# Two LoRA layers folded into one weight: the sums of U b0 moved from M3 and M7 to M3, M4 and M6

### Which function is being tuned?

```python
def L0(x, ids, W0, bias0, A0, B0):                  # x: (8 x 512 tokens, 2048), rank 16
    A, B = A0[ids], B0[ids]
    return x @ W0.T + bias0 + (x @ A.T) @ B.T       # by batch row
def L1(x, ids, W1, bias1, A1, B1):
    A, B = A1[ids], B1[ids]
    return x @ W1.T + bias1 + ((x @ A) @ B) * 2.0
x = x + L0(x, itok_B_6_15, ...)
x = x + L1(x, itok_B_0_23, ...)
```

### What does the change do?

Before, each of the slots of M3 and of M7 in a pre-pass has one `scale_c`: in M3 the two blocks with th = 1, in M7 the two with th = 0. Now a table `C_ADD` names for each pre-pass four groups of eight: the block, the product and the slots. In pass 0 they are (1, 1) in M5, slots 8 to 15; (0, 1) in M3, every other slot; (0, 0) in M4, slots 8 to 15; (1, 0) in M6, slots 1 to 8. Pass 1 has (0, 1) in M3, (1, 1) in M4, slots 0 to 7, and the last two as in pass 0. The turn of the second half of `c_acc` goes from slot 6 of M6 to slot 11. The waits of the loads that overwrite a block of U follow the new order, and one is new, ahead of the loads of block (1, 0) in M3.

```diff
-        C_TURN_AT = ((M7, 2), (M6, 6))
+        C_ADD = [((1, 1), M5, tuple(range(8, 16))), ((0, 1), M3, tuple(range(0, 16, 2))),
+                 ((0, 0), M4, tuple(range(8, 16))), ((1, 0), M6, tuple(range(1, 9)))], [
+                 ((0, 1), M3, tuple(range(0, 16, 2))), ((1, 1), M4, tuple(range(0, 8))),
+                 ((0, 0), M4, tuple(range(8, 16))), ((1, 0), M6, tuple(range(1, 9)))]
+        C_TURN_AT = ((M7, 2), (M6, 11))
+
+        def scale_at(g):
+
+            q, j = divmod(g, STEPS)
+            pl, i = divmod(q, NPROD)
+            for n, (_, at, slots) in enumerate(C_ADD[pl] if pl < PRE else ()):
+                if at == i and j in slots:
+                    return (pl * 4 + n) * KH + slots.index(j)
+            return None
...
                 if pl + 1 < NPL and i in (M7, M6) and j == 2:
                     sp.wait_ge(x_summed, n_sums(q) + KH)
                     if pl < PRE:
-                        sp.wait_ge(c_scaled, (pl * 2 + (1 if i == M7 else 2)) * KT)
+                        sp.wait_ge(c_scaled, (pl * 4 + (2 if i == M7 else 3)) * KH)
...
+                if pl > 0 and i == M3 and j == 0:
+                    sp.wait_ge(c_scaled, min(pl, PRE) * 2 * KT)
                 if pl > 0 and i == M3 and j % 2 == 0:
                     load_x(pl, 1, 0, j // 2)
...
             def scale_c(n):
 
                 pl, r = divmod(n, 2 * KT)
-                second, tile = divmod(r, KT)
-                th = 1 - second
-                half, k = divmod(tile, KH)
-                if tile == 0:
+                second, first = r // KT, r % KT == 0
+                (half, th), _, _ = C_ADD[pl][r // KH]
+                k = r % KH
+                tile = half * KH + k
+                if first:
...
-                if pl < PRE and i in (M3, M7):
-                    scale_c(pl * 2 * KT + (0 if i == M3 else KT) + j)
+                if (n := scale_at(g)) is not None:
+                    scale_c(n)
                 if pl < PRE and (i, j) in C_TURN_AT:
                     c_reduce(pl * 2 + C_TURN_AT.index((i, j)))
```

### What does the profiler show before the change?

The page is one execution under the profiler, slowest core; times in us unless marked ns, Lnnn a source line. Parts: engine busy times, 40 slices in busy tenths (PEclk is TensorE's granted clock), DMA queues, the critical chain, the costliest instruction groups (busy, mean ns, idle before and its releaser), DMA issues.

```text
span 2143.3 us, 27962 instructions
## 1 busy us (share of the span) xinstructions
PE 2077.1 (97%) x9388; PEld 1715.2 (80%) x9388; DVE 1594.9 (74%) x2177; ACT 737.2 (34%) x1298; POOL 708.3 (33%) x506
## 2 busy tenths in 40 slices
PE   4999899999999999999999999999999999999999
PEld 4887687778788878888887888888888887888887
DVE  3677767967776887687877686877776886777876
ACT  4663223233322323333333333333333333333332
POOL 1133303444121545041444140544130544221443
PEclk9999999999999999999999999999999999999999
DMA  9895838796755798564798564789574688564676
GB/s 233 261 337 156 246 113 235 214 299 205 213 165 163 213 280 271 151 203 140 214 284 292 147 222 125 212 270 314 150 221 118 214 261 303 158 218 123 210 217 197
DMA packets 322298, 459.08 MB, mean 214 GB/s; under 512 B 28012, under 2 KB 135532, under 8 KB 321644
## 3 DMA queue, kind: packets, MB, share of 16 engines
q1 hardware_dynamic: 255084, 334.59, 50.9%
q10 hardware_dynamic: 67072, 122.71, 19.1%
HBM read 383.80 MB, written 74.45 MB: 214 GB/s over the span
## 4 chain that ended last, share of the span: by engine, by line
PE 76%; DVE 12%; DMA 5%; issue 3%; SPq 2%; ACT 1%; ACTq 0%; POOL 0%; DVEq 0%
PE acc L1436 22%; PE acc L1438 22%; PE acc L1437 22%; DVE w_lo L990 4%; DVE c_acc L1096 2%; PE h_acc L1366 2%; PE h_acc L1362 2%; DVE xop_lo L1015 2%; DVE c_out L1166 2%; DVE x_sum L1005 2%; PE acc L1376 1%; DMA b_raw<-pb_t 1%; DMA w_raw<-v_t 1%; PE acc L1321 1%; PE acc L1306 1%
## 5 line engine op out<-in xcount | busy, mean ns | idle before, releaser
L1436 PE MATMUL acc<-xop_hi,w_hi 128*128 128x512 f32 x2688 | 1061.0, 395 | 34.4 <-DVE w_lo L990 30.3
L791 POOL TENSOR_TENSOR w_raw<-w_raw,w_second 128x512 f32<-128x512 f32 x464 | 655.6, 1415 | 1272.0 <-DMA w_second<-wc_t 504.8
L1437 PE MATMUL acc<-xop_hi,w_lo 128*128 128x512 f32 x2688 | 1050.4, 391 | 0.0
L1438 PE MATMUL acc<-xop_lo,w_hi 128*128 128x512 f32 x2688 | 1050.1, 391 | 0.0
L990 DVE TENSOR_TENSOR w_lo<-w_raw,w_hi 128x512 fp32r<-128x512 f32 x672 | 595.9, 890 | 386.5 <-ACT w_hi L828 383.0
L828 ACT ACTIVATE w_hi<-w_raw 128x512 fp32r<-128x512 f32 x672 | 424.0, 631 | 1169.7 <-PE acc L1438 976.7
L1436 PEld LDWEIGHTS acc<-xop_hi,w_hi 128*128 128x128 f32 x2688 | 506.9, 189 | 153.5 <-DVE w_lo L990 46.9
L1438 PEld LDWEIGHTS acc<-xop_lo,w_hi 128*128 128x128 f32 x2688 | 507.1, 189 | 106.7
L1437 PEld LDWEIGHTS acc<-xop_hi,w_lo 128*128 128x128 f32 x2688 | 507.3, 189 | 101.6
L1005 DVE TENSOR_TENSOR x_sum<-x_in 128x512 f32<-128x512 f32 x240 | 222.6, 939 | 0.1
L1166 DVE TENSOR_TENSOR c_out<-acc,c_out 128x512 f32<-128x512 f32 x304 | 201.9, 681 | 7.8 <-PE acc L1376 6.2
(11 more groups left out here) (90 smaller groups left out, 890.6 us busy)
## 6 DMA issues: line engine op xcount, KB each, us to landing
w_raw<-wc_t SPq DMA_DIRECT2D x448, 256.0 KB, 3.9
w_second<-wc_t ACTq DMA_DIRECT2D x320, 256.0 KB, 4.4
w_raw<-v_t SPq DMA_DIRECT2D x208, 256.0 KB, 4.0
w_second<-v_t ACTq DMA_DIRECT2D x144, 256.0 KB, 4.4
x_in<-x_t SPq DMA_DIRECT2D x128, 256.0 KB, 6.3
out_t<-c_out SPq DMA_DIRECT2D x128, 256.0 KB, 5.3
w_part<-w_t SPq DMA_DIRECT2D x32, 512.0 KB, 6.8
x_in<-w_t SPq DMA_DIRECT2D x64, 256.0 KB, 6.1
```

The lines of the kernel that those rows point to most:

```text
L791: nc.gpsimd.tensor_tensor(w_raw[:, r, :], w_raw[:, r, :], w_second[:, n % RAW2, :], ALU.add if sign > 0 else ALU.subtract).then_inc(w_summ ...
L1436: nc.tensor.matmul(bank[:, :], wh, xh, start=(k == 0), stop=False)
L1437: nc.tensor.matmul(bank[:, :], wl, xh, start=False, stop=False)
L1438: mm = nc.tensor.matmul(bank[:, :], wh, xl, start=False, stop=end)
```

### How long did it take before?

| | before |
|---|---|
| median of 3 runs | 2145.63 us (2142.97 to 2145.74) |
| the profiled execution | 2145.09 us, span 2143.3 us |
| TensorE busy | 2077.1 us, 97% |
| VectorE busy | 1594.9 us, 74% |
| ScalarE busy | 737.2 us, 34% |
| GpSimd busy | 708.3 us, 33% |
| the chain that ended last | PE 76%, DVE 12%, DMA 5%, issue 3%, SyncE's queue 2% |

### What happened to the run time?

About level: a run takes 0.39% less time than it did.

| | before | after |
|---|---|---|
| median | 2145.23 us (20 runs) | 2136.03 us (20 runs) |
| ratio to before | | 0.9961 (0.9948 to 0.9974) |
| the profiled execution | 2145.09 us | 2134.01 us |
| span of the trace | 2143.3 us | 2132.3 us |
| TensorE's waits for w_lo, 150 to 830 us | 24.5 us, 17 times | 13.4 us, 13 times |

9.2 us faster, 0.4%. In the two traces the third pass reaches its M3 at 870.3 us before and at 858.1 after; from there on the new kernel takes 1.1 us more (1273.05 and 1274.13 us). So the change of time lies in the two pre-passes and the first product behind them.

The account below looks back on a forecast made before the run. TensorE was taken to bound the kernel. Gains of 3.5 to 4 us in M7, 3 us in the first M3 and 0.5 us in the second pass, less 2 us given back, made about -5.5 us: 2140 us, range 2133 to 2147.

Parts of the forecast that it names:

- the other terms: Outside M7: 3 us gained in the first M3, 0.5 us in the second pass, 2 us given back for M4 and M5.
- The gain of M7: M7 of both pre-passes: without its 16 sums not bound by VectorE; of 7.8 us lost, 3.5 to 4 us gained.
- The halving for DMA: M7: DMA at 0.85, 0.97 right after, so a faster M7 meets transfers sooner; half of 7.8 us counted.
- M3 of the first pass: First M3, losing 11.5 us: eight sums fewer let VectorE lie further ahead, q_half's wait stays; 3 us gained.
- give back 2 us: M4 and first M5's tail: new sums meet evictions and x's sums in M4's same half, crowded M5 tail; 2 us lost.
- M3 of the second pass: M3 of pass 1, with eight sums fewer: 0.5 us gained.

### Why was the prediction right?

The forecast was 2140 us (2133 to 2147) with 0.54 for faster by over 0.2%; measured were 2136.03 us, 0.39% faster. The direction was right, and so was M7 as a place of gain; the sizes of the terms were off in both directions. That the sum came within 4 us is in part luck: M7 was taken for less than a third of what it gave, and the other terms, forecast at 1.5 us of gain together, came to about 1 us of loss.

**Main cause.** M7's 16 sums kept VectorE full (49.04 of 49.3 us in pass 0), so that its lead over TensorE was spent and the weight splits came late, in M7 of pass 0 and at the start of M6 in both passes. With the sums out of M7, M7 and the first five steps of M6 went from 64.7 and 63.6 us to 57.7 and 57.6, 13.0 us in all, and all four traces of kernels with M7 relieved and no operation added show 57.6 to 58.2 us there. With 16 padding operations of the same form put into M7 of the changed kernel, whose results nothing reads and nothing waits for, the stretches took 63.1 and 62.8 us and the kernel 2148.3 us, 1.0018 of the time before (0.9999 to 1.0038; the changed kernel 0.9948 to 0.9974). So it is VectorE's time in M7, and not the waits of the loads or the place of the turn. With M7's sums alone moved and M3 as before these stretches had the whole gain (57.8 and 57.6 us), but the median of the kernel was only 4.9 us below that of before (0.9974, 0.9954 to 0.9994); with M3's alone moved it was 0.8 us below (0.999, 0.9969 to 1.0011). What took the rest of the gain in the first of these two isn't shown; its interval overlaps that of the whole change.

**The gain of M7 was mis-sized: 3.5 to 4 us were taken, 13.0 measured.** The prediction read 7.8 us of loss in the two M7 and counted half of it. Its stretches were cut at the first and last sum, by VectorE's time. VectorE runs ahead, so TensorE's loss for a late M7 stands after that cut: in pass 1, M7 itself took 44.0 us before and after, and all of the loss was in M6, where two waits of TensorE (1.3 and 2.4 us) were followed by 3.4 us at half clock (0.50 granted, nine matmuls instead of fifteen). In pass 0 the five waits of M7 and the start of M6 were 1.5 us at most, and the granted clock stayed at 1.00 there. The lead is what should have been read: 3.8 us at the start of pass 1's M7, 0.7 us at its last step (the end of a step's w_lo to TensorE's first matmul of that step), and 2.4 us or more all through it after the change.

**The halving for DMA was the wrong reason for a term that exists.** The prediction halved the gain since a faster M7 would meet the transfers sooner. There is a give-back: from step 5 of pass 1's M6 to step 3 of the next M5 the kernel before took 45.1 us, the changed one 48.6. But the kernel with M7 slowed by padding operations reaches that stretch about as late in M6 as the one before (18.8 us after M6's start, 19.6 before, 13.6 after) and still takes 48.0 us, at the same DMA share. The three lines are of before, after, and that kernel (columns: stretch, us, busy and count of PE, PEld, DVE, ACT, POOL, clock, DMA share, GB/s):

```profile
792.50:837.60 45.10, 45.10 (x201) 37.07 (x200) 29.95 (x43) 15.30 (x26) 21.88 (x16) 1.00 0.93 307
```

```profile
776.90:825.50 48.60, 46.07 (x201) 37.00 (x200) 38.59 (x50) 15.41 (x26) 21.44 (x16) 1.00 0.93 310
```

```profile
789.80:837.80 48.00, 46.36 (x201) 36.80 (x200) 38.76 (x48) 15.41 (x26) 20.98 (x15) 1.00 0.93 299
```

What the two slower ones share is the eight sums in M6, with some 9 us more of VectorE in this stretch, and the later turn; the kernel with M3's sums alone moved has neither and took 45.0 us there. In the changed kernel 2.4 of the 3.5 us are waits of TensorE for VectorE's splits. Which of the two it is, the sums or the turn, was not separated. In pass 0 the same stretch varies too much to tell (49.1 and 52.9 us in two traces of the changed kernel).

**M3 of the first pass: 3 us were taken, and net nothing came.** M3 and M2 together did become 4.1 us shorter, but the first M5, which took in eight of the sums, became 4.8 us longer. The prediction's "give back 2 us" for M4 and the tail of M5 was too small for M5 and not needed for M4, which took 48.96 us before and after. With both groups put back into M3 in pass 0, the rest as changed, M5 took 142.7 us again, M3 and M2 2.7 us more, and the kernel 0.9957 of the time before, against 0.996 on the same chip with the change whole. What happens in M5: TensorE's program waits, before it fills a bank of PSUM anew, until VectorE has evicted it (`c_out<-acc`), and in a slot VectorE's sum stands ahead of its evictions. First the pair of evictions near 142 us in the kernel before and the work of TensorE that follows it (start us, us; TensorE's lines are of the chain that ended last):

```profile
140.82 1.27 DVE L1145 TENSOR_SCALAR c_out<-acc 128x512 f32<-128x512 f32 x2
142.19 0.63 PE acc L1306 x4
```

Then the same after, with the sum ahead of the pair and TensorE's half clock behind it:

```profile
142.33 0.73 DVE L1114 SCALAR_TENSOR_TENSOR c_acc<-x_in,bias,c_acc 128x512 f32<-128x512 f32 x1
143.00 1.27 DVE L1163 TENSOR_SCALAR c_out<-acc 128x512 f32<-128x512 f32 x2
...
144.37 0.99 PE acc L1324 x4
...
144.50:147.90 3.40, 3.40 (x13) 2.91 (x13) 3.40 (x3) 0.97 (x2) 1.50 (x1) 0.50 1.06 393
```

The pair starts 2.2 us later, though M5 starts only 0.3 us later; this sum and one at 132.18 us (1.78 us) stand ahead of it with no idle time of VectorE between. In both traces TensorE goes on 0.1 us after the pair ends. It idles for 2.45 us after the change and for 0.22 before. All five traces with the eight sums in this M5 have this wait, of 2.15 to 2.53 us, and a clock of 0.50 to 0.59 in the 3.4 us behind it; in the three without them TensorE waits there for 0.24 us at most, and the clock stays at 1.00. So the sums in M5 are its cause.

**M3 of the second pass: 0.5 us were taken, M2 behind it gave 2.3.** Here nothing had to be paid in M5, since the sums went to M4. With 16 padding operations put into this M3 (and 16 into M4 of pass 0), M3 and M2 became 4.6 us longer. But that the thinner M3 brings the 2.3 us isn't shown: with M3 of pass 0 as before and pass 1 as changed, M2 of pass 1 took 51.6 us, against 52.0 before the change, and the kernel was as fast as with the whole change.

The balance of the traces to the third pass's M3: 13.0 us gained in the two stretches, 2.3 in M2 of pass 1 and 1.9 from the rest of M6 in pass 0 into the M5 behind it; lost 1.0 over M5, M3 and M2 of pass 0, 0.6 in M1 and 3.5 from M6 of pass 1 into the next M5: 12.1 us. The terms of 2.3 and 1.9 us did not come in every trace. The medians say 9.2, with an interval of 0.26% of the time.

### What carries over to other kernels?

Read how far an engine that feeds TensorE is ahead, step by step, and not its busy share: a product in which it is full may pass without loss, and the next one pays when its first operands are late. Cut stretches at TensorE's own steps, or the loss is put into the wrong one and read too small (here 7.8 us instead of 13.0). Work moved out of a full product is worth what the next start loses, with the half-clock time where one follows the wait, less what the receiving products lose at their own ends.

### What did the hardware show that was not expected?

The same sum, 128x512 from two SBUF tiles, took 0.745 us in pass 0's M4 of the changed kernel and 1.216 us in pass 0's M7 of the kernel before; GpSimd, which adds weights, was busy 4.6 of 49.0 us in that M4 and 23.7 of 49.3 us in that M7. The eviction of the same size, which reads one operand from PSUM, took 0.677 to 0.680 us in M7 and M6 alike. Single operations of the kernel before show the same: the 34 sums beside which no GpSimd addition ran took 0.74 to 0.75 us each, the other 30 took 0.74 to 1.85. The Trainium skill, "GPSIMD Engine Reference", section "8. Key points", says that GpSimd shares its SBUF interfaces with VectorE and contends with VectorE instructions that have two SBUF inputs; these two traces agree. No run changed GpSimd's work alone. So an operation taken out of pass 0's M7 frees 1.2 us there and costs 0.75 in M4, but 1.13 in M6, where GpSimd was busy 20.5 of 45.0 us. Over the whole span VectorE's busy time fell from 1594.9 to 1573.7 us with the same count of instructions; 6.9 us of that are the sums, with the clearing of `c_acc` (65.1 to 58.2).
